# Attention written out anew: row-tiled scores on k masked at its copy out of PSUM

### Which function is being tuned?

```python
def _expert(x, p):
    h = _ln(relu(x @ ew1 + eb1) @ ew2 + eb2, eg, ebeta)        # x: 64 x 49 x 128, h: 64 x 49 x 256
    q, k, v = split(h @ aiw + aib, 3, axis=-1)
    q, k, v = (heads(q), heads(k), heads(v))                   # 16 heads of 16
    attn = softmax(einsum('bhqd,bhkd->bhqk', q, k) * SCALE, axis=-1)
    o = einsum('bhqk,bhkd->bhqd', attn, v).transpose(0, 2, 1, 3).reshape(h.shape)
    h = o @ aow + aob
    ...                                                        # two-way LSTM, gates, decoder, norm
```

### What does the change do?

The attention is written out for all 32 slots of an expert, with no loop inside. The scores are formed by 16 matmuls of 32 rows by 64 columns on 98 moving columns each, in place of 4 of 128 rows by 64 columns on 392. Each group of 32 rows holds two heads; k is written twice by ScalarE when it is copied out of PSUM, once with the odd heads scaled by zero and once with the even ones, and the mask operations of VectorE and GpSimd are gone. ScalarE also copies q out of PSUM, which VectorE did. GpSimd's copies of the hidden chunks are gone, the projections read them in place. The scores have one set of four PSUM banks, so those of a slot are formed once the subtraction of the slot before has read them; the transposes have one bank, and go in two halves of four, with a copy by ScalarE after each; the products by v have one bank. A projection is split in its two halves, which stand in the slot on either side of the second four transposes.

```diff
...
-CONST_COLS = [("ident", P), ("mask", 8), ("onesbd", 32)]
+CONST_COLS = [("ident", P), ("par", 2), ("onesbd", 32)]
...
+def projections():
+    order = [(name, m, 0) for name in "qkv" for m in (0, 1)]
+    for c in S8:
+        for p in range(PAIRS):
+            order += slot_projections(c, p)
+    return order + [("o", m, NCH - 1) for m in (0, 1)]
+def slot_projections(c, p):
+    name, of = (("q", c + 1), ("k", c + 1), ("o", c - 1), ("v", c + 1))[p]
+    return [(name, m, of) for m in (0, 1)] if 0 <= of < NCH else []
...
+        kz = [v.rearrange("p (m b o t) -> p m b o t", m=2, b=BC, o=2) for v in (kz0, kz1)]
...
-                def scores(u, pit, shift):
-                    c, p, st, b = u // 4 % 2, u % 4, pr[u % 2], 3 * (u % 2)
-                    pe.wait_ge(mk[u % 2].sem, mk[u % 2].after(pit, "maskp", shift))
-                    pe.wait_ge(st.sem, st.before(pit, shift))
+                                      tile(ot[c % 2], k), k == 0, k == 1)
+                    elif name == "v":
+                        if m == 0:
+                            pe.wait_ge(en[min(c + 1, NCH - 1)].sem, en[min(c + 1, NCH - 1)].before(e, 1))
+                        for pl in (0, 1):
+                            for k in (0, 1):
+                                for h in (0, 1):
+                                    b0 = k * N + (BC * c + 2 * (2 * m + pl) + h) * T
+                                    last = mm(ps[64 * h:64 * h + 64, 6 + m, pl * DF:(pl + 1) * DF],
+                                              hidden[:, b0:b0 + TP],
+                                              enc["aiw"][:, k * 3 * DF + 2 * DF:(k + 1) * 3 * DF], k == 0, k == 1)
+                    else:
+                        if (name, m) == ("q", 0):
+                            pe.wait_ge(en[c].sem, en[c].before(e, 1))
+                        for k in (0, 1):
+                            at = k * 3 * DF + (DF if name == "k" else 0) + m * P
+                            last = mm(bank(6 + m), enc["aiw"][:, at:at + P], hid2[:, k, chunk(c)], k == 0, k == 1)
+                    last.then_inc(proj_run, 1)
+                half_slots = e * (SCORE_SLOTS // 2)
+                def scores(u):
+                    c, p, st = u // PAIRS, u % PAIRS, pr[u % 2]
+                    if p == 0:
+                        pe.wait_ge(proj_kept, e * ALL_KEPT + KEPT["k", 1, c])
+                    if u:
+                        before = pr[(u - 1) % 2]
+                        pe.wait_ge(before.sem, before.after(half_slots, "shift", (u - 1) // 2))
+                    held(pe)
                     for m in (0, 1):
                         for h in (0, 1):
-                            b0 = m * CH + (2 * p + h) * T
...
+                def turn_probs(u, half):
+                    st = pr[u % 2]
+                    pe.wait_ge(st.sem, st.after(half_slots, ("exp", "turned0")[half], u // 2))
+                    for i in range(4):
+                        hp = 4 * half + i
+                        last = pe.transpose(ps[:, 4, i * P:(i + 1) * P],
                                             prob[u % 2][:, 2 * hp:2 * hp + 2, :].rearrange("p h t -> p (h t)"), ident)
                     last.then_inc(st.sem, 1)
...
+                    pe.wait_ge(pr[u % 2].sem, pr[u % 2].after(half_slots, "turned1", u // 2))
+                    if u:
+                        before = su[(u - 1) % 2]
...
-                def slot(i, u, first, final):
-                    c, p = u // 4, u % 4
-                    cit, pit = e * LOOPS + i, e * (2 * SLOTS) + i * (SLOTS // 2)
-                    scores(u, pit, u // 2)
-                    nxt = (1 - c, cit, c)
-                    has_next = not (final and c == 1)
-                    if p == 0 and not (first and u == 0):
...
+                for u in range(SCORE_SLOTS):
+                    beside = slot_projections(u // PAIRS, u % PAIRS)
+                    if u:
+                        turn_probs(u - 1, 0)
+                    scores(u)
+                    for x in beside[:1]:
+                        project(*x)
+                    if u:
+                        turn_probs(u - 1, 1)
+                    for x in beside[1:]:
+                        project(*x)
+                    if u:
+                        weigh(u - 1)
+                turn_probs(SCORE_SLOTS - 1, 0)
...
-                def q_evac(c, it, shift):
-                    dve.wait_ge(ai[c].sem, ai[c].after(it, "q", shift))
-                    for m in (0, 1):
-                        last = ts(tile(qs[c], m), bank(6 + m), enc["bq"][:, m:m + 1], DH ** -0.5, ALU.add, ALU.mult)
-                    last.then_inc(ai[c].sem, 1)
...
-                    if p == 0:
-                        dve.wait_ge(ai[c].sem, ai[c].after(cit, "kevac", cshift))
-                    kk = ks[c][:, 2 * p * T:2 * (p + 1) * T].rearrange("p (b t) -> p b t", b=2)
-                    V.tensor_tensor(masked[u % 2][:, 0, :, :, :], kk.unsqueeze(2).broadcast_to([P, 2, 8, T]),
-                                    const["mask"].unsqueeze(1).unsqueeze(3).broadcast_to([P, 2, 8, T]),
-                                    ALU.mult).then_inc(mk[u % 2].sem, 1)
...
-                    dve.wait_ge(st.sem, st.after(pit, "max", u // 2))
-                    V.tensor_tensor(prob[u % 2][:, :, 0:T].rearrange("p (m h) t -> p m h t", m=2), sc,
-                                    mx3.unsqueeze(3).broadcast_to([P, 2, 8, T]), ALU.subtract).then_inc(st.sem, 1)
-                    if p == 3 and has_next:
-                        v_evac(1 - c, cit, c)
-                    if not (first and u == 0):
-                        finish_pair((u - 1) % SLOTS, pit, (u - 1) // 2)
-                    if p == 0 and has_next:
-                        q_evac(1 - c, cit, c)
+                def slot(u):
+                    st = pr[u % 2]
+                    beside = [x[1:] for x in slot_projections(u // PAIRS, u % PAIRS) if x[0] == "v"]
+                    if u >= 2:
+                        finish_pair(u - 2)
+                    mx4 = mx[u % 2].rearrange("p (r g) -> p r g", r=4)
+                    dve.wait_ge(st.sem, st.after(half_slots, "scores", u // 2))
+                    V.tensor_reduce(mx4, scores4(), AX.X, ALU.max).then_inc(st.sem, 1)
+                    for x in beside[:1]:
+                        v_keep(*x)
+                    dve.wait_ge(st.sem, st.after(half_slots, "max", u // 2))
+                    V.tensor_tensor(prob[u % 2][:, :, 0:T].rearrange("p (r g) t -> p r g t", r=4), scores4(),
+                                    mx4.unsqueeze(3).broadcast_to([P, 4, 4, T]), ALU.subtract).then_inc(st.sem, 1)
+                    for x in beside[1:]:
+                        v_keep(*x)
...
-                def k_evac(c, it, shift):
-                    act.wait_ge(ai[c].sem, ai[c].after(it, "k", shift))
-                    for m in (0, 1):
-                        last = A(tile(ks[c], m), bank(6 + m), ID, bias=enc["bk"][:, m:m + 1])
-                    last.then_inc(ai[c].sem, 1)
...
+                def keep(name, m, c):
+                    act.wait_ge(proj_run, e * len(PROJECTIONS) + (AT[name, m, c] + 1))
+                    if name == "q":
+                        last = A(tile(qs[c % 2], m), bank(6 + m), ID, bias=q_bias[:, m:m + 1], scale=DH ** -0.5)
+                    elif name == "k":
+                        for o in (0, 1):
+                            last = A(kz[c % 2][:, m, :, o, :], bank(6 + m).rearrange("p (b t) -> p b t", t=T), ID,
+                                     bias=k_bias[:, m, o:o + 1], scale=const["par"][:, o:o + 1])
+                    elif name == "v":
+                        last = v_places(c, m, 1, lambda o, i: A(o, i, ACT.Copy))
+                    else:
...
+                def turned(u, half):
+                    st = pr[u % 2]
+                    act.wait_ge(st.sem, st.after(half_slots, ("turn0", "turn1")[half], u // 2))
+                    A(probT[u % 2][:, 4 * half:4 * half + 4, :].rearrange("p h (b t) -> p (h b) t", t=T),
+                      ps[:, 4, :].rearrange("p (hb t) -> p hb t", t=TP)[:, :, 0:T], ACT.Copy).then_inc(st.sem, 1)
...
+                def slot(u):
+                    st = pr[u % 2]
+                    beside = slot_projections(u // PAIRS, u % PAIRS)
+                    if u:
+                        turned(u - 1, 0)
+                    for x in beside[:1]:
+                        keep(*x)
+                    if u:
+                        turned(u - 1, 1)
+                    act.wait_ge(st.sem, st.after(half_slots, "shift", u // 2))
                     A(prob[u % 2][:, :, 0:T], prob[u % 2][:, :, 0:T], ACT.Exp).then_inc(st.sem, 1)
-                    if p == 1 and not (first and c == 0):
-                        store_out(1 - c, cit, c - 1, i * (2 * CH) + (c - 1) * CH)
...
-                k_evac(0, e * LOOPS, 0)
+                    for x in beside[1:]:
+                        keep(*x)
...
-                def copy_chunk(c, it, shift, at):
```

(153 more changed lines are left out.)

139 lines of the change are left out of this document (23 added, 116 removed).

### What does the profiler show before the change?

The page is one execution under the profiler, slowest core; times in us unless marked ns, Lnnn a source line. Parts: engine busy times, 40 slices in busy tenths (PEclk is TensorE's granted clock), DMA queues, the critical chain, the costliest instruction groups (busy, mean ns, idle before and its releaser), DMA issues.

```text
span 3519.9 us, 53092 instructions
## 1 busy us (share of the span) xinstructions
PE 3234.0 (92%) x19632; PEld 1698.8 (48%) x19632; DVE 1980.1 (56%) x2866; ACT 1337.8 (38%) x2484; POOL 535.9 (15%) x1033
## 2 busy tenths in 40 slices
PE   8558989999998998999998998999999898999997
PEld 4234543333784553333695553333497454333396
DVE  3666774444456774444356785444455776444445
ACT  2635432222455432222356343222356443222254
POOL 0101221111101221111100221111200221111100
PEclk9769999999999999999999999999999999999998
DMA  3010001000001001000001001000001000000000
GB/s 135 0 54 1 1 1 40 0 0 0 1 1 55 2 1 40 0 0 0 1 1 55 1 1 40 0 0 0 0 1 55 1 1 24 0 0 0 0 1 19
DMA packets 6837, 46.80 MB, mean 13 GB/s; under 512 B 672, under 2 KB 1320, under 8 KB 5032
## 3 DMA queue, kind: packets, MB, share of 16 engines
q1 hardware_dynamic: 6696, 44.85, 3.3%
HBM read 43.25 MB, written 1.61 MB: 13 GB/s over the span
## 4 chain that ended last, share of the span: by engine, by line
PE 83%; DVE 11%; ACT 4%; issue 2%; DMA 0%; DVEq 0%; POOL 0%; SPq 0%; POOLq 0%; ACTq 0%
PE ps L366 77%; PE ps L559 3%; PE ps L660 2%; DVE memory L731 2%; DVE memory L902 1%; DVE memory L919 1%; DVE memory L917 1%; ACT memory L1212 1%; DVE memory L895 1%; DVE vbd L316 1%; DVE memory L316 1%; ACT memory L1079 0%; ACT L1079 0%; DMA mixed<-in_patches 0%; ACT memory L1130 0%
## 5 line engine op out<-in xcount | busy, mean ns | idle before, releaser
L366 PE MATMUL ps<-lstm_sb,hidden 128*64 128x512 f32 x6272 | 1389.1, 595 | 8.6 <-POOL hidden L1390 8.6
L366 PEld LDWEIGHTS ps<-lstm_sb,hidden 128*64 128x64 f32 x6272 | 433.1, 136 | 826.6 <-issue 751.8
L1242 ACT ACTIVATE hidden<-ps 128x512 f32<-128x512 f32 x196 | 117.0, 597 | 730.3 <-PE ps L366 730.3
L1346 POOL TENSOR_TENSOR memory<-memory,const_sb 128x784 f32<-128x784 f32 x128 | 193.3, 1510 | 629.3 <-DVE memory L895 629.3
L972 DVE TENSOR_TENSOR cell<-cell,hidden 128x256 f32<-128x256 f32 x196 | 83.3, 425 | 353.3 <-ACT hidden L1242 353.3
L1384 POOL COPY memory<-hidden 128x128 f32 (+1 forms) x196 | 80.4, 410 | 1210.1 <-DVE hidden L985 1210.1
L1212 ACT ACTIVATE memory<-memory 128x784 f32<-128x784 f32 x128 | 111.6, 872 | 391.0 <-DVE memory L919 391.0
L960 DVE COPY ps<-bias 128x1024 f32<-128x1024 f32 x200 | 243.1, 1217 | 6.3 <-PE ps L366 6.3
L902 DVE RECIPROCAL memory<-ps 128x196 f32<-128x196 f32 x128 | 176.5, 1379 | 106.8 <-PE ps L366 105.9
L366 PE MATMUL ps<-lstm_sb_rounded,hidden_rounded 128*128 128x392 f32 x768 | 231.1, 349 | 2.2 <-ACT memory L1079 2.2
L366 PE MATMUL ps<-memory,dec_sb 128*64 128x392 f32 x1024 | 212.7, 539 | 7.4 <-POOL memory L1346 7.4
(11 more groups left out here) (252 smaller groups left out, 4663.9 us busy)
## 6 DMA issues: line engine op xcount, KB each, us to landing
lstm_sb<-in_lstmw SPq DMA_DIRECT2D x4, 4096.0 KB, 13.3
dec_sb<-in_decw SPq DMA_DIRECT2D x4, 1926.5 KB, 7.0
memory<-in_patches SPq DMA_DIRECT2D x4, 1568.0 KB, 15.3
enc_sb<-in_encw SPq DMA_DIRECT2D x4, 1416.0 KB, 9.7
mixed<-in_patches SPq DMA_DIRECT2D x4, 784.0 KB, 15.7
bias<-in_lstmb SPq DMA_DIRECT2D x4, 512.0 KB, 14.0
out<-acc SPq DMA_DIRECT2D x1, 1568.0 KB, 5.1
lstm_sb<-in_tokw SPq DMA_DIRECT2D x1, 676.5 KB
```

What stands on the lines that cost most here:

```text
L366: return pe.matmul(o, l, r, start=start, stop=stop, **kw)
L1242: A(gate[:, 0:2 * DF], ps[:, 2 * par, :], ACT.Sigmoid).then_inc(gates, 1)
L1346: G.tensor_tensor(masked[u % 2][:, 1, :, :, :], kk.unsqueeze(2).broadcast_to([P, 2, 8, T]), const["mask"].unsqueeze(1).unsqueeze(3).broadc ...
```

### What were the times without the change?

| | |
|---|---|
| median of 3 executions | 3520.77 us (3519.41 to 3523.73) |
| profiled execution, its own time | 3521.75 us |
| profiled execution, span of the trace | 3519.9 us, granted TensorE clock 0.948 of full |
| busy, share of the span | PE 92%, DVE 56%, ACT 38%, POOL 15% |
| chain that ended last | PE 83%, DVE 11%, ACT 4% |
| DVE in a slot of attention | maximum 0.97 us, subtraction 0.98 us, reciprocal 1.38 us, product by it 0.36 us, mask of k 0.96 us; in one slot of four, two copies of v of 0.42 us |
| ACT in a slot of attention | exponential 0.87 us, copy of the transposed probabilities 0.83 us |
| GpSimd in a slot of attention | mask of k 1.51 us |

### Faster or slower?

New time over old: 0.9527, so faster.

| | before | after |
|---|---|---|
| median of the timed executions | 3522.25 us (3519.41 to 3524.20, 4 runs) | 3356.32 us (3352.30 to 3356.67, 4 runs) |
| ratio, 95% interval | | 0.9527 [0.9513, 0.9540], faster |
| profiled execution, its own time | 3521.75 us | 3356.21 us |
| span of the trace, granted clock | 3519.9 us, 0.948 | 3353.4 us, 0.950 |

The change takes off 166 us. The forecast was 3436 us, with a range down to 3385: the way was right, the size half of what was measured.

The account below looks back on a forecast made before the run. It took TensorE to bound the attention: 0.6 us over 128 slots, 77 us, plus about 8 us from waits at chunk starts, made 85 us off, or 3436 us, 8 times in 10 between 3385 and 3485.

Parts of the forecast that it names:

- TensorE binds the attention: In the attention, TensorE follows one group by the next almost without a wait; four slots (one chunk) take 25.9 us.
- work taken off VectorE and GpSimd counts for little: Masks, q copy and GpSimd's copies leave engines not on the path; VectorE is busy 4.65 of a mean slot's 6.4 us.
- four row tiles stream side by side: In the score matmuls, each moving column serves 32 rows and four tiles stream together, so columns drop from 1.47 to 0.37 us.
- the scores take 0.75 us: Scores per slot: 32 loads of 64 columns come to about 0.7 us, so 0.75 us, a gain of 0.7 us a slot.
- the chain through single banks: Reciprocal to exponential with hand-overs, about 4.9 us a slot, stays just hidden behind TensorE's own work of about 5.8 us.
- jitter: In each slot, 0.1 us lost because the chain is only just hidden, leaving a gain of 0.6 us.
- waits which go at each chunk's start: At the start of each chunk, waits that go give about 8 us more, beside the 77 us from 128 slots.

### Why the forecast had the way right and half the size

The change took 166 us off, and its main cause is that the score matmuls of 32 rows work on four row groups of TensorE at once: put back over all 128 rows, in the best order tried, they make the kernel 98.5 us slower (3454.82 against 3356.32 us). The other 67 us lie almost all in the first and last slots of the four attentions. Below, the steady slots are the 24 of an expert's 32 from slot 4 to slot 27, in which chunk follows chunk; the ends are the rest, with the hand-overs from the encoder and to the LSTM.

- **That TensorE binds the attention, and work taken off VectorE and GpSimd counts for little: right in the steady slots, wrong at the ends.** In the kernel before, with its masks cut to an eighth, the steady slots gained 3.6 us of 154. In the kernel after, with a mask-sized VectorE operation put back into every slot, 16 of 123 us showed. At the ends TensorE waits: in the first expert of the kernel before it was busy 17.10 us from 320 to 340 us and 14.75 from 500 to 520, at clocks of 0.83 and 0.80, where the forecast took it as nearly always busy.
- **That the scores shrink because four row tiles stream side by side: right, and the main cause of the gain.** They went from 1.47 to 0.52 us a slot. The same 16 matmuls over 128 rows took 1.50 us when the two output halves (64 PSUM partitions each) took turns matmul by matmul. With the halves in blocks of four matmuls, as the kernel after issues them, they took 2.00 us over 128 rows and 2.00 us over one group of 32 rows, so it is the four groups at once that save, not the 32 rows.
- **That the scores take 0.75 us, worked out from the loads: too high by 0.23.** The forecast multiplied 32 loads of 64 columns by the spacing seen for loads over all 128 rows, 0.02 us. The loads of the row tiles took 0.40 us for 32; on one row group 32 took 1.87 us, spaced there by the matmuls between them. The page TensorEngine Tiling (Array Packing) of the Trainium skill, section "Tiling Modes", has it that different tiles can run loads and matmuls in parallel; the starts of the records agree, with eight loads and the first eight matmul instructions, one for each tile, all begun within 0.05 us. The scores didn't fall to a quarter of the old time either (0.37 us): the busiest tile has four instructions, which start 0.135, 0.084 and 0.084 us apart.
- **That the chain through single banks stays hidden: right in the steady slots.** The mean steady slot is 131.5 / 24 = 5.48 us, and TensorE has no wait in it that the trace shows; the chain was worked out at 4.9 us. The slot was forecast at 5.8 to 5.9 us, with 0.1 us of it set aside for jitter, which wasn't there.
- **That waits which go at each chunk's start are worth about 8 us, beside 0.6 us in each of 128 slots: the step that failed most.** The forecast reckoned every slot as a steady one. The change without its row tiles is 67 us faster than before, and its steady slots are no faster (153.6 against 154.0 us). The 67 us are at the ends, where engines wait for each other: per expert 5.3 us before the first exponential, 4.3 in the first four slots, 4.5 in slots 28 to 30, 2.4 from there to the LSTM. By stages, of the 81 us that the forecast missed, 32 are in the steady slots (90 measured, 0.6 x 96 = 58 forecast; 22 of them from the scores' size, 10 from the jitter), and 49 at the ends (76 measured, 0.6 x 32 + 8 = 27 forecast).

What makes up the gain at the ends is known in part. Cutting the masks alone in the old kernel gave 33 us, 20 of them at the ends. In the kernel after, letting the first half of each projection wait until both halves of the one before are copied out of PSUM, as before the change, made the first four slots 3.2 us longer an expert, at a lower clock, while slots 28 to 30 got shorter at a higher one, and the total didn't show it. What GpSimd's copies and the q copy on ScalarE are worth by themselves wasn't tried, and the part of the clock wasn't set apart.

The stretch at the start of the first expert's attention shows what was missed. In the kernel before TensorE stands still for a mask of k by GpSimd (1.86 us), for the copy of v (3.11) and for the exponential (2.46), and its clock falls. Its timeline:

```profile
310.72 1.54 PE L366 MATMUL ps<-memory,dec_sb 128*64 128x392 f32 x8 [1.86 <-POOL memory L1346]
315.36 2.90 PE L366 MATMUL ps<-dec_sb,enc_sb 128*128 128x392 f32 x8 [3.11 <-ACT vbd L1199]
320.73 1.75 PE L559 MATMUL ps<-const_sb,memory 128*128 128x128 f32 x8 [2.46 <-ACT memory L1212]
322.40 2.52 PE L366 MATMUL ps<-memory,dec_sb 128*64 128x392 f32 x8
```

The kernel after, from the same point:

```profile
306.75 0.59 PE L385 MATMUL ps<-dec_sb 32*64 32x98 f32 x32
310.60 4.57 PE L385 MATMUL ps<-hidden,enc_sb 128*128 128x392 f32 x8 [3.26 <-ACT vbd L1167]
315.83 0.66 PE L571 MATMUL ps<-const_sb,memory 128*128 128x128 f32 x4 [0.66 <-ACT memory L1188]
```

The waits of 1.86 and 2.46 us became none and 0.66; that for the copy of v stayed (3.26). The scores of 2.52 us are the same instructions that took 1.54 at full clock. Windows of both kernels (busy us of PE, PEld, DVE, ACT and POOL, then the granted clock, DMA share and GB/s), first before, then after:

```profile
310.00:320.00 10.00, 4.44 (x16) 1.94 (x16) 7.61 (x12) 4.20 (x8) 3.90 (x3) 1.00 0.00 1
320.00:330.00 10.00, 7.10 (x66) 4.38 (x68) 6.20 (x8) 2.45 (x4) 2.84 (x4) 0.72 0.00 0
```

```profile
310.00:320.00 10.00, 8.74 (x56) 4.82 (x56) 4.26 (x6) 6.18 (x11) 1.55 (x1) 0.83 0.00 0
320.00:330.00 10.00, 7.96 (x183) 5.01 (x184) 7.26 (x10) 5.36 (x11) 0.00 (x0) 1.00 0.01 3
```

From 320 to 330 us the granted clock is 0.72 before and 1.00 after. It falls in the kernel after too, but earlier: it is 0.83 from 310 to 320 us, where it was 1.00 before, and the projection there takes 4.57 us instead of 2.90.

A caution on the split: the parts overlap. Small masks in the old order speed its steady slots by 3.6 us, the new order without row tiles by 0.4 only. The sum 98.5 + 67 holds for this order of undoing, row tiles first. And it holds with the clocks as they were: in slots 28 to 30 the kernel without row tiles had a granted clock of 1.00 in all four experts, the kernel after 0.71 in three of them. With those slots at the 14.2 us of its fourth expert, which ran at 1.00, the row tiles would be worth some 108 us, by estimate.

### What carries over to other kernels?

Where a block-diagonal operand spends most of its rows on zeros, cut it into row tiles and place them on different row groups one after another. The gain is in the groups working at once, so price it by the instructions of the busiest tile, each with its load, and not by all loads in a row; here four groups made the scores 2.9 times as fast (1.50 to 0.52 us), not four times. Check the order of issue too: the same 16 matmuls over 128 rows took 1.50 us with the two output halves in turn, and 2.00 us in blocks. And don't price a rewrite by its steady slot times the number of slots: read the first and last slots of every stage too, with their waits and their clock, for here they held 76 of 166 us.

### What did the runs show of the hardware that was not expected?

Two kernels had scores of 2.00 us a slot: the kernel after with its 16 score matmuls over all 128 rows, and with all of them over one group of 32 rows, both in blocks of four matmuls of one output half. They differ by 54 us (3510.50 us, and 3564.87 in one execution), with steady slots alike (165.7 and 166.4 us for slots 4 to 27). The difference lies at the ends of the attention, where the clock differs: over slots 28 to 30 it is 1.00 and 0.64, over slots 0 to 3 1.00 and 0.79. Windows over the end of the first expert's attention (busy us of PE, PEld, DVE, ACT and POOL, then the granted clock, DMA share and GB/s), first 128 rows, then 32:

```profile
510.00:520.00 10.00, 8.50 (x140) 6.05 (x139) 5.64 (x6) 4.00 (x7) 0.00 (x0) 1.00 0.01 2
520.00:530.00 10.00, 7.25 (x145) 4.89 (x132) 5.98 (x7) 3.04 (x6) 0.00 (x0) 1.00 0.01 3
```

```profile
515.00:525.00 10.00, 9.23 (x100) 7.68 (x101) 3.88 (x5) 2.37 (x4) 0.00 (x0) 0.50 0.01 2
525.00:535.00 10.00, 10.00 (x106) 6.96 (x103) 3.84 (x5) 2.87 (x5) 0.00 (x0) 0.77 0.01 2
```

With 32 rows active the granted clock fell to 0.50, the 1.2 GHz level, in a stretch where TensorE's records are busier than those of the run that kept 2.4 GHz. The runs don't tell why; a single execution stands for the 32 rows, alike in all four of its experts. The kernel after shows a like loss in small: slots 28 to 30 took 17.4 us in three experts, in the first with a clock of 0.50 from 470 to 475 us, and 14.2 us in the fourth, some 10 us in all.
